# Layer 1: two weighings side by side, and half a unit between two score blocks

## What was changed

TensorE goes through the steps of layer 1 in twos. For an even `s` it now has: scores of `s + 1`, the unit of `s`, the first half of the unit of `s + 1`, scores of `s + 2`, the second half, the weighing of `s`, the weighing of `s + 1`. Where a step has no unit or two, the second unit is not cut. The unit functions take the chunks they compute; `vs` has four slots instead of two and the probabilities six instead of three. The queues of the other engines keep their order.

```diff
-        vs = sb("vs", [P, 2, 2, D])
-        prob = [sb(f"prob1_{i}", [P, N]) for i in range(3)]
+        vs = sb("vs", [P, 4, 2, D])
+        prob = [sb(f"prob1_{i}", [P, N]) for i in range(6)]
...
-                def step(kind, mb, s):
-                    if not (kind == "last" and s == S - 1):
-                        scores(mb, s + 1)
+                def unit_chunks(kind, mb, unit, chunks):
+                    if 0 in chunks:
+                        free(BEFORE[kind, unit], mb)
+                    name, n = unit
+                    dst = ps_f[BANK[kind, unit]][:]
+                    if name == "qk":
+                        queries_keys(dst, mb, n, chunks)
...
+                def steps(kind, mb, s):
+
+                    scores(mb, s + 1)
+                    for unit in units(kind, s):
+                        unit_chunks(kind, mb, unit, range(CC))
+                    then = units(kind, s + 1)
+                    begun = range(CC // 2 if len(then) == len(units(kind, s)) == 1 else 0)
+                    for unit in then:
+                        unit_chunks(kind, mb, unit, begun)
+                    if not (kind == "last" and s + 1 == S - 1):
+                        scores(mb, s + 2)
+                    for unit in then:
+                        unit_chunks(kind, mb, unit, range(len(begun), CC))
                     weigh(mb, s)
-                    for unit in units(kind, s):
-                        free(BEFORE[kind, unit], mb)
...
+                    weigh(mb, s + 1)
...
-                    if not (isinstance(ss, int) and ss < 2):
-                        dve.wait_ge(o_ps, ss - 1)
+                    if not (isinstance(ss, int) and ss < 4):
+                        dve.wait_ge(o_ps, ss - 3)
```

## What the kernel has to compute

```python
q = (conv1x1(x, Wq, bq) + PE)            # 8 heads of 32
k = (conv1x1(x, Wk, bk) + PE)
v = conv1x1(x, Wv, bv)                   # 8 heads of 64
qk = einsum('bhnd,bhdm->bhnm', q, k) / sqrt(32)
qk = softmax(qk, axis=2)                 # over n, the queries
out = einsum('bhnm,bhmc->bhnc', qk, v)
return conv1x1(mish(conv1x1(out, W1, b1)), W2, b2) + x
```

## The kernel as it stood

| | |
|---|---|
| median of the runs | 4149.65 us |
| the profiled execution, its own time | 4148.3 us |
| its span | 4146.3 us |
| TensorE products busy | 3754.6 us, 91% |
| VectorE busy | 2350.6 us, 57% |
| ScalarE busy | 1965.8 us, 47% |
| weighing of layer 1 (L1647) | 2048 passes, 499.9 us, mean 609 ns |
| scores of layer 1 (L1635) | 1024 products, 285.5 us, mean 397 ns |
| maxima of layer 1 (L1933) | 512, 602.3 us, mean 1218 ns |
| exponentials of layer 1 (L1804) | 512, 569.1 us, mean 1112 ns |

### Profiler output for the unedited kernel

One profiled execution on the slowest core, in us unless ns is written; L12 is line 12 of the kernel. 1 busy time (PEld: TensorE's weight loads), 2 busy tenths in 40 slices (PEclk: granted clock), 3 DMA queues, 4 the chain that ended last, 5 costly groups with the idle time before them and its releaser, 6 DMA issues. The chain is left out here.

```text
span 4146.3 us, 49550 instructions
## 1 busy us (share of the span) xinstructions
PE 3754.6 (91%) x14816; PEld 2162.4 (52%) x14816; DVE 2350.6 (57%) x2876; ACT 1965.8 (47%) x2783; POOL 1782.4 (43%) x935
## 2 busy tenths in 40 slices
PE   4889899899899899899899974899999999999997
PEld 3545455455455455455456431445555555555554
DVE  4454554554563553553554531567686777768676
ACT  1234344344344344344344443357575665657564
POOL 0455475476575466565466684013031312213030
PEclk7999999999999999999999997899999999999999
DMA  6344424434434434433433312325463635455452
GB/s 213 94 125 138 128 81 147 128 94 134 131 105 119 135 106 116 134 113 111 132 123 113 91 56 73 82 77 159 125 205 88 203 99 177 117 154 170 118 159 82
DMA packets 241685, 513.62 MB, mean 124 GB/s; under 512 B 45008, under 2 KB 50768, under 8 KB 239344
## 3 DMA queue, kind: packets, MB, share of 16 engines
q1 hardware_dynamic: 239344, 509.51, 40.9%
q10 hardware_dynamic: 2048, 0.53, 0.1%
HBM read 326.65 MB, written 115.34 MB: 107 GB/s over the span
## 5 line engine op out<-in xcount | busy, mean ns | idle before, releaser
L1262 POOL TENSOR_TENSOR zacc<-zacc,prob 128x1024 f32<-128x1024 f32 x448 | 1084.6, 2426 | 637.3 <-ACT prob L808 637.2
L1090 DVE TENSOR_REDUCE nmax<-ps_s 128x1 f32<-128x1024 f32 x512 | 626.5, 1224 | 811.4 <-PE ps_s L632 809.2
L808 ACT ACTIVATE prob<-ps_t 128x1024 f32<-128x1024 f32 x512 | 524.3, 1024 | 1178.2 <-PE ps_t L614 619.3
L1804 ACT ACTIVATE prob<-ps_s,nmax 128x1024 f32<-128x1024 f32 x512 | 569.1, 1112 | 505.7 <-DVE nmax L1933 501.4
L1933 DVE TENSOR_REDUCE nmax<-ps_s 128x1 f32<-128x1024 f32 x512 | 602.3, 1218 | 229.9 <-PE ps_s L1635 215.0
L648 PE MATMUL ps_o<-prob,vt 128*64 128x512 f32 x2048 | 510.4, 620 | 1.1 <-ACT prob L808 1.1
L1647 PE MATMUL ps_o<-prob,vs 128*64 128x512 f32 x2048 | 499.9, 609 | 5.1 <-DVE vs L1944 4.4
L613 PE MATMUL ps_t<-qa,ka 128*128 128x512 f32 x1024 | 456.3, 446 | 36.7 <-ACT prob L808 26.7
L632 PE MATMUL ps_s<-ka,qa 128*128 128x512 f32 x1024 | 361.3, 434 | 134.5 <-DVE nmax L1090 96.7
L614 PE MATMUL ps_t<-qb,kb 70*128 70x512 f32 x1024 | 412.4, 403 | 0.0
L520 PE MATMUL ps_f<-x0h,wqk 128*128 128x512 f32 x960 | 354.3, 410 | 20.7 <-DVE ssq L1120 13.1
(11 more groups left out here) (218 smaller groups left out, 5462.9 us busy)
## 6 DMA issues: line engine op xcount, KB each, us to landing
wm<-split_weights SPq DMA_DIRECT2D x114, 512.0 KB, 4.2
split_queries_keys<-sh SPq DMA_DIRECT2D x128, 256.0 KB, 2.0
split_queries_keys<-sl SPq DMA_DIRECT2D x128, 256.0 KB, 2.2
wqk<-split_qk_weights SPq DMA_DIRECT2D x60, 512.0 KB, 4.3
xraw<-in_x SPq DMA_DIRECT2D x8, 2048.0 KB, 7.7
qa<-split_queries_keys SPq DMA_DIRECT2D x64, 256.0 KB
ka<-split_queries_keys SPq DMA_DIRECT2D x64, 256.0 KB
qb<-split_queries_keys SPq DMA_DIRECT2D x64, 256.0 KB
```

The lines of the kernel that those rows point to most:

```text
L808: act.activation(prob[SLOT[i]][:], ps_t[:], ACT.Exp).then_inc(exp_ok, 1)
L1090: dve.tensor_reduce(nmax[:, at:at + 1], ps_s[:], AX_X, ALU.max, negate=True).then_inc(max_ok, 1)
L1262: pool.tensor_tensor(zacc[j][:], zacc[j][:], prob[SLOT[2 * s + j]][:], ALU.add).then_inc(zacc_ok, 1)
L1804: act.activation(prob[SLOT[i + j]][:], ps_s[j][:], ACT.Exp, bias=nmax[:, n:n + 1], accum_out=zsum[:, n:n + 1]).then_inc(exp_ok, 1)
```

## Measured

The edit cost 3.7% of the run time.

The kernel takes 4301.65 us (median of 4 runs, 4299.63 to 4304.15) against 4148.74 us for the kernel before in the same comparison: ratio 1.037, interval 1.0352 to 1.0388, or 153 us more. The direction was the forecast one; the size was not, since 4301.65 lies above the range that ended at 4295.

What follows compares the result with a forecast made beforehand. The prediction took TensorE to set the pace in layer 1. About 120 us of bank waits against 40 us saved, plus a little for restarts, gave 4235 us, range 4180 to 4295.

Steps and rivals of the forecast that it cites:

- The direction: Whole kernel: slower than the kernel before, chance 0.89; faster 0.08, within 0.2% 0.03.
- TensorE sets the pace: Layer 1: TensorE is busy 198.59 of 200 us at full clock, with a step taking 5.76 us.
- the passage between products and weighing: Layer 1 steps on TensorE: some 0.3 us per step goes to passing from products to weighing and back.
- The saving: Two weighings together make the passage once in two steps; over 128 pairs at most about 40 us saved.
- The waits for a bank of hidden units, of queries and keys, and of the second convolution: Second unit of a pair, layer 1: 17 us per full batch, about 120 us over seven batches.
- A wait for hidden units: TensorE wants the bank after 3.75 us, emptying comes 4.8 us after the scores began: about 1.1 us waited.
- The waits for queries and keys: Second unit of a pair: estimated at as much as for hidden units, 1.1 us, in four pairs a batch.
- The second convolution: Second unit of a pair: about 2 us waited (2.7 in the row, with a gather ahead), four pairs a batch.
- units for values: Second unit of a pair: its bank is emptied right after the maxima, so TensorE hardly waits at all.
- Restarts after a wait add a little: TensorE in layer 1: restarting after bank waits adds a little to the time; no separate size was given.
- The other side that the forecast named: Emptying comes early enough once engines have more room, leaving only the saving: 4110 us; faster was given 0.08.

## Review

### Why the direction was right and the size was not

The main cause of the 153 us: the second unit of each pair of steps begins before the accumulator bank that it fills has been read. The waits of TensorE for such a bank, by the trace, went from 3.6 to 142.8 us in layer 1; from 2660 us on they went from nothing to 135.5 us. When both weighings were set ahead of the second unit, so that they still stood side by side, the 135.5 us fell to 6.5 and the kernel to 4163.54 us, 0.5% above the kernel before, where the change is 3.7% above. When only one score block more was put ahead of the second unit, these waits were 31.7 us and the kernel took 4237.06 us. With one weighing put back in front of both units they were 33.5 us and it took 4210.49 us.

Point by point:

- That TensorE sets the pace and that the passage between products and weighing costs about 0.3 us was right: a pair without a wait takes 11.24 instead of 11.52 us. The saving, forecast at 40 us at most, is some 33 us, 0.28 for each of the 117 pairs with a unit.
- The waits for a bank of hidden units, of queries and keys, and of the second convolution were forecast at about 120 us in all, and they came to 30.2 + 36.4 + 54.8 = 121.4 us. That the sum came out is in part luck. A wait for hidden units was forecast at 1.1 us and was 1.08, but TensorE wanted the bank 3.92 us after the first score block of the pair, not 3.75 (the rows of the kernel before give 1.00 + 2.89 = 3.89), and got it after 5.00, not 4.8. The waits for queries and keys, forecast at 1.1 each, sum to 5.2 us in one image (0.78, 1.42, 0.78, 2.23) where four times 1.1 was said. The second convolution, forecast at about 2 us a pair, had 1.7 in two pairs, 2.04 in one where a weight load came last, and 3.42 in one. The 3.42 and the 2.23 have the same reason, one that the forecast did not see: a GpSimd subtraction of 2.4 us came to lie on a VectorE operation in the chain to the bank. With the two subtractions held back until the bank had been read, layer 1 took 20 us less in the trace (the kernel 4266.55 us, with 12 us of the difference ahead of layer 1, where nothing was changed).
- The forecast that units for values would hardly wait at all failed at one place, the turn of the image loop. There VectorE and ScalarE both start late. In the changed kernel's timeline, the idle time before an operation stands in brackets:

```profile
3225.21 2.36 DVE L1952 TENSOR_REDUCE nmax<-ps_s 128x1 f32<-128x1024 f32 x2 [2.80 <-issue]
3225.72 1.28 ACT L1936 ACT_TABLE_LOAD   x1 [1.83 <-issue]
...
3227.48 0.68 DVE L1988 TENSOR_TENSOR vt<-ps_f,bv 128x512 f32<-128x512 f32 x1
...
3228.22 0.50 PE L1656 MATMUL ps_f<-xh,wqk 128*128 128x512 f32 x1 [2.77 <-DVE vt L1988]
```

  Five such waits make 14.1 us. The kernel before had the same late start (14.3 us of issue ahead of its maxima between 2850 and 4000 us), but no bank was wanted so soon behind it.
- "Restarts after a wait add a little", some 5 us in the forecast of 4235, was far too small. Around a wait of 1.08 us, 3.97 us passed from the start of the first unit to that of the second (3252.84 less 3248.87), where 2.75 pass without one, so 0.14 us is added to what the trace calls idle; over 86 waits about 12 us. The larger part is the clock. After a wait of 3.42 us a score block and half a unit took 3.96 us instead of 2.36, at a granted clock of 0.57 where all is 1.00, between the levels of 1.2 and 2.4 GHz. Over the whole of layer 1 the granted clock was 0.97, against 0.99 in the kernel before. From the distances between the starts of products, those in the stretches at the lower level took 50 us longer than the same products do at the upper one, against 12 us before: 38 us more, by estimate.
- The forecast left out the steps without a unit, in the first image and in the last. There the exponentials set the pace, and before the change a weighing filled each wait for them. Side by side, both weighings stand behind a score block that itself has waited. The timeline of the changed kernel in such a pair, 2690.40 less 2680.19 = 10.2 us, where two such steps of the kernel before took 8.0 (2693.50 less 2685.54):

```profile
2680.19 1.20 PE L1637 MATMUL ps_s<-qs,ks 128*128 128x512 f32 x4
2683.48 0.73 PE L1637 MATMUL ps_s<-qs,ks 128*128 128x512 f32 x2 [2.09 <-ACT prob L1823]
2684.61 1.22 PE L1637 MATMUL ps_s<-qs,ks 128*128 128x512 f32 x2 [0.40 <-ACT prob L1823]
2685.76 4.71 PE L1649 MATMUL ps_o<-prob,vs 128*64 128x512 f32 x16
2690.40 1.19 PE L1637 MATMUL ps_s<-qs,ks 128*128 128x512 f32 x4
```

  The weighings take 4.71 us here, where they take 3.65 at full clock. Two stretches of this kind grew by 6.8 and 7.3 us, 14 together, and their granted clock fell from 1.00 and 0.98 to 0.83 and 0.82. By estimate some 13 of the 14 us are that lower clock (40.9 x 0.17, and 39.0 x 0.18 less 31.7 x 0.02), and they are part of the 38. With one weighing put back in front of both units the two stretches took 32.5 and 31.0 us, and the growth was gone.

The sum as the traces give it: in layer 1 TensorE stood idle 192 us where it was 48 before, 144 more, of which 139 are the waits for a bank and 6 are waits for exponentials. The lower clock adds 38, and the products at full clock took 29 us less: 144 + 38 - 29 = 153. The 29 hold the 33 saved and the 12 of restarts; their other 8 us I have not separated.

The step of the forecast that failed is what follows from a wait, called a little: some 50 us, 38 of the lower clock and 12 of restarts. To it come the waits of units for values at the turn of the loop, 14.1 us where hardly anything was put, and the steps without a unit, for which no term stood: their longer waits for exponentials, about 6 us, and their share of the lower clock. The price of the other bank waits, about 120 us, held.

The other side that the forecast named, that the bank would be emptied early enough to leave only the saving, did not happen. Even with the bank waits gone, both weighings being set ahead of the second unit, the saving did not come: score blocks at uneven distances waited for exponentials, a second block took 1.34 us instead of 0.91, and a pair 11.40 instead of 11.52.

### What to carry to other kernels

When blocks are reordered on the engine that sets the pace, take for each block that moves forward, in the trace, the time from the start of the work that must come before its buffer is emptied to the end of the emptying, and compare it with the work that now stands in between. Count what a wait leaves behind as well: here the lower clock and the restarts took 50 us beside 139 us of waits. Do it for the edges too: the turn of the loop, and the steps in which the filling work is missing, since a block taken out of a wait there leaves the wait to stand idle, and here the granted clock fell with it. A passage of 0.3 us saved is worth less than one wait of 1 us made, and the same order that saves it may bunch other blocks that need even distances.

### What I had not expected of the hardware

A VectorE operation on two tensors in SBUF, 0.68 us by itself, took 2.67 us when it began 0.25 us after a GpSimd subtraction of 2.38 us, and ended 0.54 us after that. The Trainium skill, page "SBUF — State Buffer", section "SBUF: two separate sides", describes the pair of ports that the two engines share as an exclusive lock, kept for a whole instruction; this trace agrees, since the operation's time beyond the GpSimd one is about what it takes alone.

TensorE's clock after a wait was not set by that wait alone. In the changed kernel a wait of 2.23 us was followed by six products in 1.49 us at 3384.76 us, at full clock, and by six in 2.73 us at 3589.24 us, at a granted clock of 0.52. After 3.42 us of waiting the stretch from 3319.4 to 3323.4 us had a granted clock of 0.57, while with two GpSimd subtractions held back a wait of 2.20 us was followed by a score block of 0.91 us, full pace. In that same kernel, waits of 2.26 and 2.86 us were followed by score blocks of 1.70 and 1.71 us. From the windows view of the changed kernel, with the stretch behind the wait first and the one after it:

```profile
3319.40:3323.40 4.00, 4.00 (x13) 2.85 (x11) 2.35 (x2) 1.62 (x3) 2.89 (x3) 0.57 0.45 117
3323.40:3327.00 3.60, 3.60 (x18) 1.07 (x17) 1.12 (x3) 0.72 (x2) 0.00 (x0) 1.00 0.73 235
```
